# Binary FFN of an audio tower: one-hot matmuls against an in-SBUF sign table, or an indirect DMA per token row

### Which function is being tuned?

```python
def _L0_ffn_ref(x, weight, proj_w, proj_b, scale):     # weight (1, 8, 64, 64), x (B, 1, 64)
    xh = jnp.transpose(x, (1, 0, 2))
    gate = jax.nn.sigmoid(jnp.einsum('hbi,ei->hbe', xh, proj_w) + proj_b)
    gate = (gate > 0.5).astype(x.dtype)                # 8 bits per token: 256 patterns
    w = jnp.einsum('hbe,heio->hbio', gate, weight)     # sum of the chosen experts
    y = jnp.einsum('hbi,hbio->hbo', jnp.sign(xh), jnp.sign(w))
    return jnp.transpose(y * scale, (1, 0, 2))

h = tok(x); h = h + attn(layernorm(h)); h = h + ffn(layernorm(h))
```

### What does the change do?

The packed table is stored once to DRAM, as 256 rows of 2,048 f16 numbers. Stage F computes each token's pattern number on VectorE; GpSimd issues three indirect DMAs per image, each fetching one row of 4 KB for every token of a tile into `entry`. In stage X VectorE multiplies the rows by the token's signs (six products of 125 x 1,024 elements, f16, in place; the signs are repeated over the 32 packed outputs with a stride of zero and runs of four), and TensorE adds up over inputs by 48 matmuls of an entry block against the identity, which also transposes. The sign's transposition, the one-hots and the copies of ScalarE go, and the order lists are rewritten. `work` keeps three banks, two in the ring and one for the sums. Cut to its core:

```diff
-LOOKS = PAIRS // 2
+LOW = 4
+PARTS_X = 6
+ENTRY = PAIRS * C
-BANKS = 3
+BANKS = 2
 TENSOR = """
-    scores packed attend k0   scores sum q0   scores look0 q1   scores k1 final
-    scores gate0 look1 v0 look2 attend look3 gate1 look4   scores look5 look6 attend   scores look7 sgnT
-    scores look8 attend v1 look9   scores v2 look10 look11 attend   scores look12 logit
-    scores look13 tokT look14 look15   scores attend one0 one1
+    scores k0   scores sum q0 attend   scores q1   scores k1 attend   scores final gate0   scores red0 attend gate1
+    scores red1 v0   scores red2 attend v1   scores red3 zT v2   scores red4 attend logit   scores red5 tokT
+    scores attend
     """.split()
 SCALAR = """
-    exp   exp   exp packed   exp k0 sum q0   exp   exp q1   exp k1   exp   exp   exp gate0 v0 sign look2
-    exp gate1   exp look6   exp   exp   exp sgnT   exp v1 look9   exp v2   exp   exp   exp look12 logit
-    exp   exp   exp tokT bits   exp one0 one1
+    exp exp k0   exp exp q0   exp sum exp q1   exp exp k1   exp exp gate0   exp exp gate1   exp exp sign v0
+    exp exp v1   exp zT exp v2   exp exp   exp exp tokT   exp exp packed
     """.split()
 VECTOR = """
-    max   max inverse   max   max gate_old   max   max inverse k0   max   max q0 look0 q1   max k1
-    max final inverse look1   max   max variance look3 look4   max   max inverse look5   max
-    max look7 look8   max   max inverse gate_new   max look10   max look11   max inverse   max look13
-    max look14   max look15
+    max max inverse   max max k0   max q0 max inverse   max gate_old max q1   max k1 max inverse   max final max prod0
+    max prod1 max inverse   max variance max prod2   max prod3 max inverse   max gate_new max prod4
+    max prod5 max inverse   max index max
     """.split()
 GPSIMD = """
-    values values output square values norm values signs next1 values signs next2 signs values signs
-    next3 next4
+    values output values square values norm values next1 next2 values next3 next4 values gather
     """.split()
...
+                if at(s, 0):
+                    sp.wait_ge(tab_ready, 4)
+                    sp.dma_start(stored_table.rearrange("(h p) c -> p h c", p=128), table[:]).then_inc(tab_stored, 16)
...
-                def look(r):
...
-                    pe.matmul(o[:, 0:N], table[:, 0, 128 * r:128 * r + 128], onehot[par][:, 0, :], start=True, stop=False)
-                    pe.matmul(o[:, 0:N], table[:, 1, 128 * r:128 * r + 128], onehot[par][:, 1, :], start=False,
-                              stop=True).then_inc(work_full, 1)
...
+                def reduce(i):
+                    t, u = i // 2, i % 2
+                    pe.wait_ge(prod_ready, PARTS_X * (s - 2) + i + 1)
                     if i == 0:
+                        geq(pe, pack_copied, s - 2)
+                    for k in range(8 * u, 8 * u + 8):
+                        mm = pe.matmul(pack[:, TP * t:TP * t + TP], entry[0:TP, t, 128 * k:128 * k + 128], ident[0:TP, 0:TP],
+                                       start=(k == 0), stop=(k == 15), skip_group_check=True)
+                    if u == 1:
+                        mm.then_inc(reduced, 1)
...
-                def look(r):
-                    name = f"look{r}"
-                    dve.wait_ge(work_full, ring.filled(name))
-                    dve.tensor_tensor(prod[:, r, :], work[:, ring.bank(name), 0:N], zxT[par][:, 1, :],
-                                      ALU.mult).then_inc(work_dve, 1)
+                def product(i):
+                    t, u = i // 2, i % 2
+                    dve.wait_ge(gathered[t], 16 * (s - 1))
+                    dve.wait_ge(sign_ready, s - 1)
+                    e = entry[0:TP, t, ENTRY // 2 * u:ENTRY // 2 * (u + 1)].rearrange("p (a c l) -> p a c l", c=PAIRS, l=LOW)
+                    signs = sgn[par][:, t, C // 2 * u:C // 2 * (u + 1)].rearrange("p (a l) -> p a l", l=LOW)
+                    dve.tensor_tensor(e, e, signs.unsqueeze(2).to_broadcast([TP, C // 2 // LOW, PAIRS, LOW]),
+                                      ALU.mult).then_inc(prod_ready, 1)
...
+                def index():
+                    dve.wait_ge(work_full, ring.filled("logit"))
+                    dve.scalar_tensor_tensor(bits[:], work[0:TP, ring.bank("logit"), 0:TT * E].rearrange("p (t e) -> p t e", e=E),
+                                             0.0, power[:], ALU.is_gt, ALU.mult).then_inc(work_dve, 1)
+                    dve.wait_ge(work_dve, ring.freed("logit"))
+                    with nc.allow_low_precision(reason="a sum of distinct powers of two below 256 is exact"):
+                        dve.tensor_reduce(idx[0:TP, :], bits[:], AX.X, ALU.add).then_inc(idx_ready, 1)
...
-                def apply_signs(i):
...
+                def gather():
+                    if at(s, 1):
+                        pool.wait_ge(tab_stored, 16)
+                    if "X" in st:
+                        pool.wait_ge(reduced, TT * (s - 1))
+                    pool.wait_ge(idx_ready, s)
+                    pool.tensor_tensor(mark[:], half[0:1, 0:1], half[0:1, 0:1], ALU.mult).then_inc(marked, 1)
+                    for t in range(TT):
+                        pool.indirect_dma_start(entry[:, t, :], None, stored_table,
+                                                bass.IndirectOffsetOnAxis(ap=idx[:, t:t + 1], axis=0)).then_inc(gathered[t], 16)
```

More of the change, by code:

```diff
@@ L70 @@
 GPSIMD = """
-    values values output square values norm values signs next1 values signs next2 signs values signs
-    next3 next4
+    values output values square values norm values next1 next2 values next3 next4 values gather
     """.split()
-USES = [n for n in TENSOR if n not in ("scores", "attend")]
-SHARED = ["look2", "look6", "look9", "look12"]
+REDS = [f"red{i}" for i in range(PARTS_X)]
+USES = [n for n in TENSOR if n not in ("scores", "attend", *REDS)]
 STAGE = {"tokT": "T", "q0": "P", "q1": "P", "k0": "P", "k1": "P", "gate0": "P", "gate1": "P",
-         "v0": "P", "v1": "P", "v2": "P", "final": "F", "sgnT": "F", "logit": "F", "one0": "F", "one1": "F",
-         "packed": "Y", "sum": "Y"}
@@ L80 @@
-STAGE.update({f"look{i}": "X" for i in range(LOOKS)})
-FREED_BY_ACT = {*SHARED, "logit", "tokT", "sum", "packed", "gate0", "gate1", "sgnT", "one0", "one1", "v0", "v1", "v2"}
+         "v0": "P", "v1": "P", "v2": "P", "final": "F", "zT": "F", "logit": "F", "index": "F", "gather": "F", "sign": "F",
+         "packed": "X", "sum": "Y"}
+STAGE.update({f"red{i}": "X" for i in range(PARTS_X)})
+STAGE.update({f"prod{i}": "X" for i in range(PARTS_X)})
+FREED_BY_ACT = {"tokT", "sum", "gate0", "gate1", "zT", "v0", "v1", "v2"}
@@ L129, in build @@
 def build(nc, x, conv_w, conv_p, out_w, ln_g, ln_b, w_in, gate_b, w_fin, fin_b, experts, proj_w, proj_b,
-          scale, c_ident, c_sel, c_sum, c_pat, c_score, c_bias, out):
+          scale, c_ident, c_sum, c_pat, c_power, out):
     with ExitStack() as ctx:
@@ L143, in build @@
         attend = psum("attend", [128, 512])
-        work = psum("work", [128, BANKS, 512])
+        work = psum("work", [128, 3, 512])
         cw = sb("cw", [BC, BLOCKS * TAPS, BC])
@@ L166, in build @@
         pwl = sb("pwl", [128, E], F16)
-        pb = sb("pb", [E, 1])
+        pb = sb("pb", [1, TT, E])
+        ones = sb("ones", [1, TP])
         ident = sb("ident", [128, 128], F16)
-        sel = sb("sel", [128, LOOKS, PAIRS], F16)
         sums = sb("sums", [128, PAIRS])
         pat = sb("pat", [CHUNKS * E, CHUNKS, PATTERNS])
-        score = sb("score", [E, PATTERNS], F16)
-        sbias = sb("sbias", [128, 2])
+        power = sb("power", [TP, TT, E])
         half = sb("half", [128, 48])
@@ L182, in build @@
         stat = sb("stat", [TP, 6, B, TT])
-        sg = sb("sg", [128, 2, 2, PAIRS * C], F16)
-        table = sb("table", [128, 2, PAIRS * C], F16)
+        sg = sb("sg", [128, 2, 2, ENTRY], F16)
+        table = sb("table", [128, 2, ENTRY], F16)
+        stored_table = nc.dram_tensor("sign_table", (PATTERNS, ENTRY), F16).ap()
         zn = sb("zn", [TP, 2, TT, C])
@@ L207, in build @@
         st3 = sb("st3", [TP, 5, TT])
[L208 to L215, removed]
+        zsg = sb("zsg", [TP, TT, 2, C], F16)
+        sgn = [sb(f"sgn{i}", [TP, TT, C], F16) for i in range(2)]
+        zxT = sb("zxT", [128, N], F16)
+        bits = sb("bits", [TP, TT, E])
+        idx = sb("idx", [128, TT], mybir.dt.uint32)
+        mark = sb("mark", [1, 1])
+        entry = sb("entry", [128, TT, ENTRY], F16)
         pk = sb("pk", [128, N])
@@ L250, in build @@
         split_ready, sign_ready = sem("split_ready"), sem("sign_ready")
-        bits_ready, signed = sem("bits_ready"), sem("signed")
+        bits_ready, idx_ready, prod_ready, reduced, pack_copied = (
+            sem(n) for n in ("bits_ready", "idx_ready", "prod_ready", "reduced", "pack_copied"))
+        tab_stored, marked = sem("tab_stored"), sem("marked")
+        gathered = [sem(f"gathered{t}") for t in range(TT)]
```

(128 more changed lines are left out.)

### Where does the old version spend its time?

One profiled execution on the slowest core, in us unless ns is written; L12 is line 12 of the kernel. 1 busy time (PEld: TensorE's weight loads), 2 busy tenths in 40 slices (PEclk: granted clock), 3 DMA queues, 4 the chain that ended last, 5 costly groups with the idle time before them and its releaser, 6 DMA issues.

```text
span 498.2 us, 10931 instructions
## 1 busy us (share of the span) xinstructions
PE 430.1 (86%) x2934; PEld 220.2 (44%) x2934; DVE 381.3 (77%) x879; ACT 394.5 (79%) x1171; POOL 313.0 (63%) x575
## 2 busy tenths in 40 slices
PE   3999935678898999999999999999989898988693
PEld 1566612233344454445454545454545444443341
DVE  1234456767898989899898989898989898989342
ACT  1232464689999999999999999999999999989241
POOL 4231868636385858586767767677777753645644
PEclk9999985889999999999999999999999999999768
DMA  7500032405141414232322323141405050500000
GB/s 174 144 1 0 1 68 58 101 22 119 24 109 33 102 38 96 49 86 58 73 69 62 78 53 89 42 100 31 108 23 125 9 131 2 135 9 0 9 1 17
DMA packets 25513, 30.51 MB, mean 61 GB/s; under 512 B 5805, under 2 KB 24709, under 8 KB 25478
## 3 DMA queue, kind: packets, MB, share of 16 engines
q1 hardware_dynamic: 25478, 30.09, 25.7%
HBM read 3.96 MB, written 1.54 MB: 11 GB/s over the span
## 4 chain that ended last, share of the span: by engine, by line
PE 50%; ACT 23%; issue 9%; POOL 8%; DVE 7%; DMA 1%; ACTq 1%; SPq 1%; DVEq 0%; POOLq 0%
ACT probs L736 14%; PE attend L570 9%; PE work L540 7%; PE scores L590 7%; PE work L541 6%; PE scores L444 3%; POOL stat L942 3%; DVE mx L879 3%; PE scores L425 3%; PE work L560 3%; PE attend L425 2%; ACT qk L658 2%; PE work L498 2%; DMA pat<-in_c_pat 1%; ACT znT L715 1%
## 5 line engine op out<-in xcount | busy, mean ns | idle before, releaser
L736 ACT ACTIVATE probs<-scores,mx 125x375 f32<-125x375 f32 x384 | 217.9, 577 | 11.8 <-DVE mx L879 10.2
L879 DVE TENSOR_REDUCE mx<-scores 125x1 f32<-125x375 f32 x384 | 196.1, 540 | 15.2 <-PE scores L590 13.8
L590 PE MATMUL scores<-stack 128*125 128x375 f16 x384 | 105.2, 346 | 19.2 <-DMA stack<-qk 11.4
L855 DVE TENSOR_TENSOR prod<-work,zxT 128x375 f16<-128x375 f32 x192 | 103.5, 543 | 17.3 <-PE work L541 15.2
L540 PE MATMUL work<-onehot,table 128*128 128x375 f16 x256 | 86.4, 337 | 8.1 <-ACT gate L666 3.9
L959 POOL TENSOR_TENSOR vn<-vv,ri 125x128 f32<-125x128 f32 x96 | 38.7, 404 | 82.2 <-DVE ri L865 82.1
L570 PE MATMUL attend<-probs,vn 125*32 125x375 f32 x768 | 81.6, 497 | 5.5 <-POOL vn L959 5.3
L541 PE MATMUL work<-onehot,table 128*128 128x375 f16 x256 | 86.1, 337 | 0.0
L736 ACT ACTIVATION_READ_ACCUMULATOR probs<-scores,mx 125x1 f32 x384 | 80.4, 209 | 0.0
L590 PEld LDWEIGHTS scores<-stack 128*125 128x125 f16 x384 | 47.5, 137 | 72.5 <-ACT probs L736 31.6
L987 POOL TENSOR_TENSOR prod<-pat,zxT 128x375 f16<-128x375 f16 x64 | 57.3, 898 | 2.4 <-ACT pat L707 2.2
(11 more groups left out here) (118 smaller groups left out, 693.1 us busy)
## 6 DMA issues: line engine op xcount, KB each, us to landing
stack<-qk SPq DMA_DIRECT2D x256, 93.8 KB, 2.2
pat<-in_c_pat SPq DMA_DIRECT2D x4, 512.0 KB, 9.2
out<-yo SPq DMA_DIRECT2D x16, 93.8 KB
w<-in_w_in SPq DMA_DIRECT2D x2, 256.0 KB, 7.6
cw<-in_conv_w SPq DMA_DIRECT2D x1, 384.0 KB, 4.2
ow<-in_out_w SPq DMA_DIRECT2D x1, 260.0 KB
ex<-in_experts SPq DMA_DIRECT2D x1, 128.0 KB, 3.8
sel<-in_c_sel SPq DMA_DIRECT2D x1, 128.0 KB
```

Of the source, the lines that this page charges most:

```text
L590: pe.matmul(scores[0:TP, p, i, 0:N], slots[:, 0, 2 * p + i, hg, TP * t:TP * t + TP], slots[:, 1, 2 * p + i, hg, :], start=True, stop=True) ...
L736: act.activation(probs[:, g % SLOTS, i, :], scores[0:TP, h % 2, i % 2, 0:N], ACT.Exp, scale=-1.0, bias=mx[:, g % SLOTS, i:i + 1], accum_ou ...
L855: dve.tensor_tensor(prod[:, r, :], work[:, ring.bank(name), 0:N], zxT[par][:, 1, :], ALU.mult).then_inc(work_dve, 1)
L879: dve.tensor_reduce(mx[:, k // 4 % SLOTS, k % 4:k % 4 + 1], scores[0:TP, k // 2 % 2, k % 2, 0:N], AX.X, ALU.min).then_inc(max_ready, 1)
```

### What were the times without the change?

| what | value |
|---|---|
| median of 3 runs | 500.19 us (497.62 to 500.34) |
| span of the profiled execution | 498.2 us (the runs listed are other executions; the page gives the span alone) |
| TensorE, VectorE, ScalarE, GpSimd busy | 430.1, 381.3, 394.5, 313.0 us |
| chain that ended last | TensorE 50%, ScalarE 23%, issue 9%, GpSimd 8%, VectorE 7% |
| DMA | 30.51 MB, mean 61 GB/s |

### Faster or slower?

The changed kernel takes 619.34 us (median of 4 runs, 608.33 to 631.41) against 500.25 us. That is 112 us slower. The mean granted clock of those two over the whole run was 0.82 and 0.85, where the kernel before had 0.96: the loss of clock that the trace shows is in them as well, and smaller.

A forecast was written before the change was run, and what follows sets the result against it. ScalarE bounds the old kernel; afterwards two engines near 19.6 us were to make an image of about 21.5 us, against 24.07. 500.2 - 39 (15 images x 2.6) + 4 = 465 us, range 447 to 496.

The forecast's parts named there:

- The count of work: Per image: ScalarE 3.6 to 4 us less, TensorE at least 2 us less, VectorE near 19.7 us.
- two engines near 19.6 us that wait for each other, at today's 97% or a little less: ScalarE and VectorE, each near 19.6 us per image, make an image of 20.6 to 21.8, say 21.5 us.
- ScalarE was to lose 3.6 to 4 us of busy time per image: ScalarE, per image: about 4.8 us of durations go, counted as 3.6 to 4 us for overlap, leaving about 19.5.
- The products on VectorE were to run at twice the rate of the table's operation: VectorE: six all-f16 products at double rate cost about 3.9 us, dropping it to near 19.7; thought likelier.
- the single rate: VectorE: one element per cycle, six products 7.3 us; VectorE about 22.5 us, the image about 24.
- TensorE was to do at least 2 us less per image: TensorE: loses 32 matmuls of 375 columns, gains 48 of 125, at least 2 us less per image.
- The gathers were to be hidden ahead of the first product: DMA: 1.57 MB per image needs about 7 us, with nearly half an image before the first product.
- The last images, with nothing to hide a gather behind, were to lose 4 us: End of the run: the last images cannot hide a gather and give back about 4 us.
- The strongest way to the other side: Products at single rate or waiting on GpSimd's queue: image 24.2 us, tail adds 4, 506 us; slower 0.11 overall.

### Why was the prediction wrong?

The forecast was 465 us, 35 us faster; measured are 619 us in the median of all runs, 612 us in the two that the comparisons go by, against 500 us. The count of work was mostly right. The step that failed was "two engines near 19.6 us that wait for each other, at today's 97% or a little less": it took the busiest engine's work as the length of an image, and with it that the new order lists would keep the engines as full as the old ones did. In the trace an image took 33.4 us, with VectorE busy 62% and ScalarE 58% of it.

**The main cause is the order of GpSimd's instruction list against TensorE's.** The change rewrote both. On GpSimd the second `vn`, the scaled values that attention's matmuls wait for, moved behind the 3.4 us of the output; on TensorE the attend matmuls that need it moved ahead of the final projection. Since GpSimd's next work (the FFN's layer norm) needs that projection, and the third and fourth `vn` stand behind that work, TensorE, VectorE and GpSimd took turns. TensorE idled 74.8 us for `vn`, where it was 5.3 us. With nothing changed but the place of `vn` in GpSimd's list the kernel took 523.9 us: 88 of the 112 us, the clock that came back with it included. Moving only the second `vn` back ahead of the output gave 47 us of them (564.9 us). The same swap in the kernel before cost nothing (500.8 against 500.7 us), because TensorE there asks for that `vn` later, behind the final projection. That TensorE's new list is the other half of the cause follows from this, from the 41 us that needed the `vn` earlier than their old places, and from the timelines; that list was not put back by itself.

**The clock amplified it.** Behind many of the waits TensorE ran at 1.2 GHz: the mean granted clock from 300 to 400 us was 0.76 where it was 1.00. Of the 44 attend groups behind a wait of over 0.7 us, 23 took 1.48 us instead of 0.84, 14 took 0.84, and 7 lay between. With 48 idle-filling matmuls added per image the clock was 0.98 and the kernel took 586 us, 26 us less in spite of the added work. The removal of 32 table matmuls was not enough to lose the clock: with `vn` made earlier and the same few matmuls it was 0.97. The Trainium skill (TensorE: Matmul & The Clock Gate, HAM oscillation — how this bites in real kernels) describes a kernel whose waits between bursts of matmuls put the engine back to the lower clock each time, so that every burst starts slow; the trace agrees in part, with 0.50 from 342 to 354 us behind a wait of 2.28 us, but 14 of the 44 groups behind a wait ran at the full clock. The prediction had no term for the clock.

Point by point:

- ScalarE was to lose 3.6 to 4 us of busy time per image: it lost (394.5 - 332.1) / 16 = 3.9. Right.
- The products on VectorE were to run at twice the rate of the table's operation. They did: 680 ns in the median for 1,024 elements, where the same number took 1,218 ns in the f16 operation that builds the table. The Trainium skill (VectorE: DVE Perf Modes, The perf-mode tier table) gives a 16-bit tensor_tensor in SBUF twice the base rate, and the trace agrees: 1.8 times as fast as that other operation. Their mean is 741 ns, the longest 1,066. VectorE's busy time fell by (381.3 - 358.5) / 16 = 1.4 us per image. The forecast took it from 22.0 to 19.7, or 2.3; its own terms, 6.5 us out and 3.9 in, make 2.6 (and 22.8 at the single rate, not 22.5). Measured were 6.5 out, 4.4 in for the six products, and 0.6 more in VectorE's other work.
- TensorE was to do at least 2 us less per image. At nearly the full clock, with `vn` made earlier, its busy time was 392.1 us where it was 430.1, or 2.4 us less per image. Right.
- The gathers were to be hidden ahead of the first product: the products waited 7.0 us for them in the whole run. But each takes GpSimd 0.985 us to issue, which no row of before priced. The forecast's sum had nothing for it. Leaving out 45 of 48 gave about 5 us in the changed kernel (607.2 against 612.3 us), where other waits covered them, and 14.6 us with `vn` made earlier (509.3 against 523.9), where the first `vn` of the next image stands right behind them.
- The last images, with nothing to hide a gather behind, were to lose 4 us. From the start of the last attend matmul to the end it was 36.7 us, before 36.9: they lost nothing. The whole loss lies between the first and the last attend.
- The strongest way to the other side was named as products at the single rate or a wait for the gathers, at 506 us. Neither was the cause. The lists of TensorE and GpSimd, printed in the diff, were not read against each other.

What stays open: the last 9 us (509.3 against 500.3 us, with `vn` made earlier and no gathers). One wait of 1.8 us per image is left in that trace, for the `vn` behind GpSimd's work for the next image. Three GpSimd operations of the FFN's layer norm take 919 to 1,017 ns in the mean where they took 507, and TensorE idles 24.7 us in all for VectorE's products. None of these was tried by itself, nor were two PSUM banks in the ring instead of three, or the new lists of ScalarE and VectorE; in the changed kernel ScalarE's 102.1 us of waiting for the gate's matmuls fell to 32.2 us with the move of `vn` alone.

### What carries over to other kernels?

In a hand-ordered pipeline, the work removed from the fullest engine is a forecast of time only after the new lists are read pairwise: for each result that another engine waits for, look at what stands ahead of it in its producer's queue, and whether any of that needs something the consumer issues behind its own wait. When every engine's busy share falls at once and the granted clock with it, look for the pair with the largest wait, here one row of the page, before suspecting the new transfers. A wait on TensorE can cost twice, as idle time and as slower matmuls behind it; here the second part was about 26 us of 112.

### What did the runs show of the hardware?

- An indirect DMA of 128 rows of 4 KB occupied GpSimd 0.985 us (937 to 1,222 ns), with 0.3 us between two, and landed 5.7 us after its issue (4.3 to 7.4). The 48 of them moved 25.17 MB in 11.8% of the 16 DMA engines' span.
- VectorE's f16 products, which read two operands from SBUF, and GpSimd's operations on SBUF slow each other. GpSimd's c, q and z (125 x 192, f32), 506 to 507 ns in the mean in the kernel before, took 892 to 942 ns in the mean, and a product took 674 to 1,066. The row of GpSimd's c at 346.76 us (1.06 us) lies beside this one of VectorE in the kernel after:

```profile
346.78 0.68 DVE L821 TENSOR_TENSOR entry<-entry,sgn 125x1024 f16<-125x1024 f16 x1
```

  There c is stretched and the product is not. In another image of the same trace it is the other way round:

```profile
313.46 0.51 POOL L941 TENSOR_TENSOR c<-x,st 125x192 f32<-125x192 f32 x1
313.48 1.03 DVE L821 TENSOR_TENSOR entry<-entry,sgn 125x1024 f16<-125x1024 f16 x1
```

  The Trainium skill (GPSIMD Engine Reference, Key points) says that GpSimd shares its SBUF interfaces with VectorE and contends with instructions that have two SBUF inputs; the trace agrees with that. In the kernel before, VectorE's products read PSUM and SBUF, and c, q and z kept their 507 ns, so this cost came with the change.
- Matmuls that compute nothing needed made a kernel faster, by 26 us of 612, with TensorE's granted clock at 0.98 where it was 0.76.
- Short waits do not always cost the clock. With `vn` made earlier, TensorE still waited over 0.7 us ahead of 26 attend groups, mostly 1.8 and 1.0 us, and 22 of them took 0.84 us, at the full clock; in the changed kernel it was 14 of 44.
